# GpSimd's sums and the next x1's statistics in the LayerNorm stretch, keys, values and part of the out-projection in the first chunk

### What does this kernel compute?

```python
x = layernorm(x + mamba(x))              # x: 2 x 2048 tokens x 512, float32
x = layernorm(x + cross_attention(x, ctx_1024, mask))
x = layernorm(x + ffn(x))

# mamba: xz = x @ W_in + b_in; u = silu(xz[:, :1024]); z = xz[:, 1024:]
#        h = h * exp(dt * A) + dt * u * B over 2048 steps, 1024 channels x 16 states
#        out = ((h . C + D * u) * silu(z)) @ W_out + b_out      "out-projection"
# attention: 16 heads of 32; keys = ctx @ wk + b_k, values = ctx @ wv + b_v, ctx has 77 rows per batch
#        softmax(where(mask == 0, -1e9, q . k / sqrt(32))) . v, then @ wo + b_o
# ffn:   hidden = x @ W1 + b1                                   # 2048 wide
#        relu(hidden + gain * sin(theta + 0.1 * hidden)) @ W2 + b2
```

### Which lines change?

In the second stage GpSimd's `o_bias` now waits for the low half of the attention output of the chunk before, and `x1_bias`, `x1_sum` and `x2_bias` follow; before, `x2_bias`, `o_bias` and `x1_sum` came after the scores of the chunk's first tile. VectorE's statistics and normalization of the next x1 move from between the two `probabilities` to the stretch of the other LayerNorms, ahead of `fraction(b, 0)`. ScalarE's square root for them follows the one for the last LayerNorm, and its first `probs_out` comes ahead of `relu(b, 5)`. Chunk 0 gets a list of its own (`first`): keys and values are computed there, not at the end of the first stage; the first x1 is summed by GpSimd at steps 60 and 61 of the last scan chunk; six out-projection tiles use the free PSUM tile `nat` and stand between scores, probabilities and attention; four weight pieces are split in the body of chunk 1. The bodies after the last chunk are merged into one.

```diff
@@ first stage, last chunk, GpSimd; keys_values at steps 60 to 63 is removed from TensorE and ScalarE
-                if s == 32:
+                if s == OUT_AT:
                     pool.wait_ge(s_pj, NC * PIECES)
...
+                if s == 60:
+                    pool.wait_ge(s_first, 32)
+                    pool.wait_ge(s_oe, 2)
+                    nc.gpsimd.tensor_tensor(a["x0"], a["x0"], a["o0"], ALU.add).then_inc(s_fb, 1)
+                if s == 61:
+                    pool.wait_ge(s_fb, 1)
+                    nc.gpsimd.tensor_tensor(a["x0"], a["x0"], x_t[:, 0:1, :].broadcast_to([P, 2, D]), ALU.add)\
+                        .then_inc(a["s_x0"], 1)
@@ second stage, TensorE
+            def first():
+                keys(0)
+                x1_transposed(0, 0)
+                values(0)
+                queries(0)
+                pe.wait_ge(s_kv, 2)
+                scores(0, 0, 0, (0, 1), ())
+                scores(0, 0, 0, (2, 3), ())
+                scores(0, 1, 0, (0, 1), ())
+                keys(1)
+                scores(0, 1, 0, (2, 3), ())
+                values(1)
+                out_projection(0, 0, nat)
+                out_projection(0, 1, nat)
+                probs_t(0, 0, (0, 1, 2, 3))
+                attend(0, 0, 0)
+                out_projection(0, 2, nat)
+                probs_t(0, 1, (0, 1, 2, 3))
+                attend(0, 1, 0)
+                out_projection(0, 3, nat)
+                attention_out(0)
+                out_projection(0, 4, nat)
+                out_projection(0, 5, nat)
@@ second stage, ScalarE, body (its list for chunk 0 splits the weights between these steps)
+                if not late:
+                    weights_high(9)
                 if more:
                     deviation("x1", 0, c + 2)
+                if not late:
+                    act.wait_ge(s_wlo, len(pieces))
...
+                if front:
+                    exps(c, 1)
+                sine(b, 5)
+                hid_out(b, 6)
                 if front:
                     probs_out(c, 0, (0, 1))
-                if back:
-                    hid_out(b, 7)
+                relu(b, 5)
+                sine(b, 6)
+                hid_out(b, 7)
@@ second stage, VectorE, body
                 if late:
                     statistics("w2", 2, d, x2[:, par, :, :])
+                if not late:
+                    for n in range(6, len(pieces)):
+                        weights_low(n)
+                if more:
+                    statistics("x1", 0, c + 1, x1[:, 1 - par, :, :])
                 if front:
                     mask(c)
                 if late:
                     normalize("w2", 2, d, x2[:, par, :, :])
...
+                if more:
+                    normalize("x1", 0, c + 1, x1[:, 1 - par, :, :])
+                fraction(b, 0)
...
-                if more:
-                    statistics("x1", 0, c + 1, x1[:, 1 - par, :, :])
                 if front:
                     probabilities(c, 1)
-                if more:
-                    normalize("x1", 0, c + 1, x1[:, 1 - par, :, :])
@@ second stage, GpSimd, body
+                for m in ops:
+                    y_low(m * NT)
+                if more:
+                    pool.wait_ge(s_avl, c * NT)
+                    o_bias(c + 1)
                 if front:
                     x1_bias(c, par)
-                if back:
-                    pool.wait_ge(s_scp, b_scores(c, front))
-                    x2_bias(c - 1, 1 - par)
                 if more:
                     x1_sum(c + 1, 1 - par)
+                x2_bias(c - 1, 1 - par)
+                for m in ops:
+                    y_low(m * NT + 1)
```

More of the change, by code:

```diff
@@ L648, in evacuate_out @@
                     act.wait_ge(s_zout, 16 * 4 * NC)
[L649 to L662, removed]
+                if i >= 4:
+                    act.wait_ge(s_ost[i % 2], 16 * (i // 2 - 1))
+                nc.scalar.activation(a["o0"][:, i, :] if i < 2 else zs[:, i % 2, :], pj[:, :], ACT.Copy, scale=UNSCALE).then_inc(s_oe, 1)
             first = PLANS[0]
@@ L1035, in load_y @@
             def load_y(i):
[L1036 to L1052, removed]
+                load(y_first[i % 2] if i < OPS_FIRST * NT else y_t[:, :, :], a["y_t"].rearrange("(j p) t -> p j t", p=P)
+                     [:, :, EARLY_OUT * TC + i * P:EARLY_OUT * TC + (i + 1) * P], s_yt[i % 2])
@@ L1056, in load_piece @@
                 load(pieces[n][0], pieces[n][1], s_stage[(n - 2) % 4])
-            def body(c, par, batch, front, back, late, ops, more):
+            def first():
+                load_mask(0, 0)
+                for dst, name in ((b_q, "b_q"), (b_1, "b_1"), (theta, "theta"), (w_re, "w_re"), (w_im, "w_im")):
+                    load(dst[:, :], a[name], s_small)
+                load_y(0)
+                load_y(1)
+                for n, name in enumerate(("b_out", "b_o", "b_2")):
+                    load(rows[:, n, :], a[name].broadcast_to([P, D]), s_rows)
+                for s in range(2):
+                    load(w_out[:, s, :, :], a["w_in_rows"][:, :, 2 * D + s * D:2 * D + s * D + D], s_wout)
+                load_next(0, 0)
+                for n in range(2, 6):
+                    load_piece(n)
+                for i in range(OPS_FIRST * NT):
+                    sp.wait_ge(s_yl, i + 1)
+                    if i + 2 <= OPS_FIRST * NT:
+                        load_y(i + 2)
+                    if i + 6 < len(pieces):
+                        load_piece(i + 6)
+                    store_projection(i)
@@ L1059, in body @@
+            def body(c, par, batch, front, late, ops, more):
                 if more:
-                    if back:
-                        sp.wait_ge(s_rwo, c * NT)
+                    sp.wait_ge(s_rwo, c * NT)
                     load(x1[:, 1 - par, :, :], chunk_rows("x", c + 1), s_xin)
@@ L1075, in body @@
                         i = m * NT + t
-                        if not (isinstance(i, int) and i == (CHUNKS - EARLY_OUT) * NT - 1):
+                        if i < (CHUNKS - EARLY_OUT) * NT - 1:
                             sp.wait_ge(s_yl, i + 1)
                             load_y(i + 1)
[L1079 to L1086, removed]
+                        store_projection(i)
+                if not front:
+                    sp.wait_ge(s_x["w2"], c * NT)
+                    load(chunk_rows("out", c - 1), x2[:, 1 - par, :, :], s_out)
+            all_chunks(sp, first, body)
             sp.wait_ge(s_out, CHUNKS * 16)
@@ L1103, in natural, with x1_transposed @@
                 return last
-            def x1_transposed(c, par, back):
+            def x1_transposed(c, par):
                 pe.wait_ge(s_x["x1"], (c + 1) * NT)
-                if back:
+                if not (isinstance(c, int) and c == 0):
                     pe.wait_ge(s_rwo, c * NT)
@@ L1123, in queries, with out_projection, keys, values @@
                     last.then_inc(s_qp, 1)
-            def out_projection(c, m, t):
-                i = m * NT + t
+            def out_projection(c, i, into):
+                t = i % NT
                 pe.wait_ge(s_yl, i + 1)
-                pe.wait_ge(s_q, (c + 1) * KD)
-                pe.wait_ge(s_oe, i - 1) if not (isinstance(i, int) and i < 2) else pe.wait_ge(s_wout, 32)
-                natural(sps[:, t, :], y16, w_out, NJ, t, 0, NJ).then_inc(s_op, 1)
+                if i == 0:
+                    pe.wait_ge(s_wout, 32)
+                if into is sps:
+                    pe.wait_ge(s_q, (c + 1) * KD)
+                elif i >= 2:
+                    pe.wait_ge(s_oe, i - 1)
+                else:
+                    pe.wait_ge(s_kv, 4)
+                natural(into[:, t, :], y16, w_out, NJ, t, 0, NJ).then_inc(s_op, 1)
+            def keys(batch):
+                if batch == 0:
+                    pe.wait_ge(a["s_kv_loaded"], 16 * (len(a["kv_small_loads"]) + 2))
+                    pe.wait_ge(a["s_ones"], 1)
+                for t in range(KD):
+                    for k in range(KD):
+                        last = mm(nat[:, batch, t * CTX:(t + 1) * CTX], wk[:, k, t * P:(t + 1) * P], ctx_t[:, k, batch, :],
+                                  start=(k == 0), stop=(k == KD - 1))
+                last.then_inc(s_kvp, 1)
+            def values(batch):
+                out = fps[0:CTX, batch, :, :].rearrange("p i t -> p (i t)")
+                for k in range(KD):
+                    mm(out, ctx_t[:, k, batch, :], wv[:, k, :], start=(k == 0), stop=False)
+                mm(out, ones, b_v, start=False, stop=True).then_inc(s_kvp, 1)
             def hidden(b, n):
@@ L1250, in body @@
                     probs_t(c, 1, (0, 1))
-                if back:
-                    second(b, 4, (1,))
+                second(b, 4, (1,))
                 if front:
                     probs_t(c, 1, (2, 3))
-                if back:
-                    second(b, 5, (0,))
+                second(b, 5, (0,))
                 if front:
```

(219 more changed lines are left out.)

337 lines of the change are left out of this document (130 added, 207 removed).

### What does the profiler show before the change?

One profiled execution on the slowest core, in us unless ns is written; L12 is line 12 of the kernel. 1 busy time (PEld: TensorE's weight loads), 2 busy tenths in 40 slices (PEclk: granted clock), 3 DMA queues, 4 the chain that ended last, 5 costly groups with the idle time before them and its releaser, 6 DMA issues. The chain is left out here.

```text
span 3495.7 us, 48928 instructions
## 1 busy us (share of the span) xinstructions
PE 2900.8 (83%) x18996; PEld 1292.6 (37%) x18996; DVE 2765.5 (79%) x3063; ACT 2036.6 (58%) x3638; POOL 1841.8 (53%) x950
## 2 busy tenths in 40 slices
PE   5888889889888898898888857888888887888888
PEld 2222222222222222222222324555555555555565
DVE  3999999999999999999998726655666666666665
ACT  4776676677767766777675423444444444444454
POOL 3788978978879889798799631111111111111100
PEclk8999999999999999999998977999999999899999
DMA  4112111111121111111215261111000000000000
GB/s 141 49 46 64 46 58 46 34 58 52 46 64 46 58 46 34 58 43 55 75 44 167 85 196 32 38 38 38 26 21 25 20 20 20 20 20 20 21 7 13
DMA packets 120534, 173.55 MB, mean 50 GB/s; under 512 B 13297, under 2 KB 48753, under 8 KB 119794
## 3 DMA queue, kind: packets, MB, share of 16 engines
q1 hardware_dynamic: 120306, 170.42, 15.2%
HBM read 101.18 MB, written 67.11 MB: 48 GB/s over the span
## 5 line engine op out<-in xcount | busy, mean ns | idle before, releaser
L811 POOL TENSOR_TENSOR h<-h,c_rep 128x1024 f32<-128x1024 f32 x512 | 1198.6, 2354 | 279.7 <-ACT carry L584 278.9
L744 DVE TENSOR_TENSOR_SCAN h<-r_ps,carry,h 128x512 f32<-128x512 f32 x768 | 947.2, 1284 | 12.6 <-ACT r_ps L578 12.2
L578 ACT ACTIVATE r_ps<-r_ps,decay 128x512 f32<-128x512 f32 x1024 | 631.2, 656 | 358.1 <-PE r_ps L334 357.5
L731 DVE TENSOR_TENSOR h<-u_ps,b_rep 128x1024 f32<-128x1024 f32 x512 | 624.3, 1219 | 61.3 <-PE u_ps L345 60.4
L345 PE MATMUL u_ps<-dtu,spread 32*128 32x512 f16 x2048 | 319.7, 391 | 103.0 <-DVE h L731 102.4
L334 PE MATMUL r_ps<-dt,spread 32*128 32x512 f16 x2048 | 315.3, 387 | 56.8 <-DVE h L744 44.2
L1709 POOL TENSOR_TENSOR x<-x,rows 128x1024 f32<-128x1024 f32 x16 | 40.2, 2511 | 572.5 <-PE sps L1096 572.5
L357 PE MATMUL y_ps<-h,gather 128*32 128x512 f32 x2048 | 287.3, 629 | 55.4 <-POOL h L811 55.4
L744 DVE TENSOR_TENSOR_SCAN h<-r_ps,zero,h 128x512 f32<-128x512 f32 x256 | 315.0, 1278 | 6.9 <-ACT r_ps L578 6.7
L40 PE MATMUL nat<-region,act 128*128 128x512 f16 x512 | 213.4, 417 | 85.4 <-DVE act L1529 85.4
L40 PE MATMUL fps<-x,region 128*128 128x256 f16 x1024 | 279.7, 273 | 2.4 <-issue 2.4
(11 more groups left out here) (234 smaller groups left out, 5882.2 us busy)
## 6 DMA issues: line engine op xcount, KB each, us to landing
u_t_dram<-u SPq DMA_DIRECT2D x16, 1024.0 KB, 4.9
z_t_dram<-zs SPq DMA_DIRECT2D x32, 512.0 KB, 3.0
uz<-u_t_dram SPq DMA_DIRECT2D x64, 256.0 KB, 3.9
uz<-z_t_dram SPq DMA_DIRECT2D x64, 256.0 KB, 4.2
y_t_dram<-y SPq DMA_DIRECT2D x64, 256.0 KB, 2.4
region<-y_t_dram SPq DMA_DIRECT2D x32, 256.0 KB, 3.6
x<-dram_x SPq DMA_DIRECT2D x16, 512.0 KB, 3.7
o_in<-o_dram SPq DMA_DIRECT2D x16, 512.0 KB, 4.6
```

What stands on the lines that cost most here:

```text
L578: nc.scalar.activation(bank, bank, ACT.Exp, scale=decay[:, col:col + 1]).then_inc(s_da, 1)
L731: nc.vector.tensor_tensor(h[:, g % H_GROUPS, o:o + 2, :], u_ps[:, :, :], b_rep[:, c % 2:c % 2 + 1, :].broadcast_to([P, 2, TS]), ALU.mult). ...
L744: nc.vector.tensor_tensor_scan(row, r_ps[:, 2 * (pair % 2) + o, :], row, start, ALU.mult, ALU.add)\
L811: nc.gpsimd.tensor_tensor(rows, rows, c_rep[:, c % 2:c % 2 + 1, :].broadcast_to([P, 2, TS]), ALU.mult)\
```

### How fast was the old version?

| | |
|---|---|
| median of 3 runs | 3502.72 us (lowest 3502.21) |
| profiled execution, own time | 3497.45 us |
| its span | 3495.7 us |
| busy: PE, VectorE, ScalarE, GpSimd | 83%, 79%, 58%, 53% |
| granted TensorE clock, mean | 0.929 of full |
| second stage, 2700 to 2788 us: PE, VectorE, ScalarE, GpSimd busy | 73.67, 59.13, 41.33, 10.06 of 88 us |

### What did the forecast say?

TensorE was taken to carry the second stage's chain, with two waits per body from VectorE and ScalarE. Sum: 3503 - 140 - 12 - 28 + 5 = 3328 us, said as 3330 us, range 3268 to 3410 us.

### Faster or slower?

Faster: a run takes 4.5% less time than it did.

The changed kernel takes 3344.43 us (median of 4 runs, 3341.09 to 3346.39) against 3502.47 us for the kernel before (median of 4): a ratio of 0.9548, 95% interval 0.953 to 0.9567. One of the four executions of the kernel before took 4486.67 us, the others 3501.79 to 3502.72 us; nothing on record says why, and the ratio leaves it out. The profiled execution took 3345.45 us, its span is 3343.7 us.

What follows compares the result with a forecast made beforehand.

Steps and rivals of the forecast that it cites:

- The main cause: Second stage: GpSimd's sums after the scores stretch VectorE's fractions; moving them closes nearly all of TensorE's up to 5.7 us wait.
- The wait for the emptied probabilities: Second stage: TensorE's 6.8 us wait per body for ScalarE mostly closes by moving statistics and square root and emptying earlier.
- The LayerNorm stretch: VectorE takes 3 us more where it idles 4.08 us; overlapping sums may stretch normalizations by about 2 us.
- 10 us in each of 14 bodies: Second stage: of 12 us of TensorE holes per body, 10 are gained, partly by higher clock; 140 us in all.
- 140 less 5: Second-stage bodies: 140 us gained over 14 bodies, less about 5 us given back by four weight pieces left for chunk 1.
- Chunk 0: Start of the second stage, 134 us before: 12 us saved by summing x1 during the scan, about 28 us by earlier scores.
- 12 us for the start: Chunk 0: summing the first x1 during the scan removes 12 us.
- 28 us for the rest: Chunk 0: scores no longer behind six out-projection tiles save about 28 us, net of keys and values.
- The other side: Sums stretch VectorE's LayerNorm work 7 us per body, chunk 0 becomes load-bound: near 3510 us; slower by over 2%: 0.02.

### Why was the prediction right, and which of its steps missed?

The time measured, 3344.4 us, lies 14 us above the 3330 us foretold and inside the range of 3268 to 3410 us. It rested on two waits of TensorE in every body of the second stage: up to 5.7 us for the low half of the first activation unit, and 6.8 us for ScalarE's emptying of the first transposed probabilities.

- **The main cause.** GpSimd's three sums of 128 x 1024 behind the first scores held up VectorE's fractions and the first low half, and TensorE behind them. With the sums put back there, on top of the statistics put back, the kernel went from 3361.4 to 3455.4 us, TensorE's wait for the low half from 4.4 to 85.4 us; with seven eighths of those sums left out in that same place it came back to 3350.1 us. So 94 of the 158 us gained come from where the sums stand, measured with the statistics put back. This step held: the wait of up to 5.7 us per body closed nearly whole (85.4 to 4.4 us in the change itself). The 94 us are 60 us of TensorE's idle time in the second stage (81 us more for this low half, 16 us less for the low half of y in the out-projection) and 34 us of its busy time for the same matmuls, at a granted clock of 0.91 in place of 0.94 there; no run separates the clock. Bodies 6 to 14 alone gained 98.2 us: 74.4 by the sums' place, 5.7 by the statistics' place, and the kernel with both put back was still 18.1 us faster there than the kernel before. What it still has of the change in these bodies is ScalarE's emptying ahead of the relu and smaller moves; no run takes these apart.
- **The wait for the emptied probabilities.** Most of it was expected to go by the next x1's statistics and square root leaving the softmax and by the emptying standing ahead of a relu. This was sized too high: it closed by about half: 6.8 us per body became 0.6 us, but 3.0 us came up at `attend`, where the probabilities meet the values, two attention steps later. The new places of the statistics and of the emptying did little each: undoing only the former costs 17.0 us, undoing only the latter 5.7 us. Undoing the latter keeps 4.1 us of wait per body, in one piece. The two overlap: either alone shortens the same wait (105.2 us in the kernel before with the one at `attend`, 80.6 and 76.3 us with one of the two undone, 68.4 us with both moves).
- **The LayerNorm stretch.** Two microseconds per body were allowed for normalizations stretched by the sums. In the steady bodies they took 1.00 us for two, as before, since the sums had ended. That hangs on the statistics of the next x1 standing ahead of them and waiting for the last but one sum: with the statistics put back alone two normalizations took 2.85 us and an operation on the mask 2.27 us in place of 0.24. What did run beside the sums was `bn_stats` and the low half with one input in PSUM, at their undisturbed times, and the operation on the mask. VectorE's 4.08 us of idle time ahead of the first fraction took up the added 3 us; in its place stands a wait of 2.5 us for `x1_sum`. The first fraction starts 1.3 us after its input was ready, and TensorE has no wait that ends with it.
- **10 us in each of 14 bodies.** This is the step that was mis-sized. Bodies 6 to 14 gained 10.9 us each; bodies 1 to 5, which also hold two out-projection tiles (body 1 the last weight pieces too), gained 4.4 us each. The sum, 98.2 + 21.9 = 120 us, stands against 140 less 5. What was overlooked: the load of the body's second y tile stands in SyncE's list behind a store of finished rows that waits for a normalization on VectorE, and the change had moved the next x1's statistics, with the sums that they wait for, ahead of that normalization. In bodies 2 to 5 the load left 14.7 to 17.1 us after the body's first transposes, in place of 10.6 to 11.0. TensorE's wait for the tile's low half rose from 6.3 us in bodies 1 to 5 to 33.6 us. GpSimd computes that low half behind its sums, but in body 3 it had been idle for 8.1 us by then. With this load issued ahead of the store the kernel took 3316.4 us, 28.0 us less, and bodies 1 to 5 gained 10.5 us each over the kernel before. With the statistics alone put back the wait was still 30.5 us, as the sums then stretched that normalization itself; with statistics and sums both put back the load left 12.5 us after the first transposes and the wait was 14.1 us. Body 1 has no such store: it gained 2.7 us with either order, with 8.6 us of waiting for the low half of y, ahead of which the chain has the next x1's load, sums and statistics.
- **Chunk 0.** 12 us for the start and 28 us for the rest were counted; 30.5 us came in all, so the 28 us were mis-sized too. The first transposes of x1 come 16.9 us earlier, of which 3.3 us because the scan's stage ends sooner; in the traces of the changed kernel and of its variants, whose first stage is the same, these transposes begin anywhere from 2003.8 to 2008.7 us, so these 3.3 us need not come from the change. The rest of chunk 0 gained 13.5 us. The trace shows keys and values on the chain with 26.5 us, and TensorE waiting 11.8 us for `p_t` behind a y load of 7.24 us and a weight piece of 1.89 us in ScalarE's list. That these two ate the difference is read from the trace; no run took them out.
- **The other side.** The case against was that the sums stretch VectorE's LayerNorm work by 7 us per body and chunk 0 becomes bound by its loads, for about 3510 us. The stretch of the fractions themselves was 5.7 us, not 7 (7.5 us in place of 1.8), and giving all gains back makes 3503 us; the 3510 us are no sum of named terms. Neither came: the changed kernel's mask operation grew by 0.3 to 0.6 us in the two bodies read (0.53 and 0.77 us in place of 0.21), and chunk 0 ran shorter than before. The stretch is real all the same: 3.9 us on the mask and the normalizations in the body read with the statistics put back alone.

The sum of the terms as measured between the two traced executions, whose spans differ by a little less than the medians (158.0 us): 30.5 (start and chunk 0) + 21.9 (bodies 1 to 5) + 98.2 (bodies 6 to 14) + 1.4 (end) = 152.0 us, the difference of the spans. Against the forecast that is 8.2 us more in bodies 6 to 14, 23.1 us less in bodies 1 to 5 with the 5 us for weight pieces counted there, 9.5 us less up to chunk 1 and 1.4 us more at the end. That bodies 6 to 14 came so near 10 us each is in part luck: TensorE waited 8.9 us less in each, and the other 2.0 us are its busy time at a granted clock of 0.95 in place of 0.92, which the forecast had not sized.

### What carries over to other kernels?

Look for VectorE operations whose duration differs between executions and ask what GpSimd runs beside the long ones; then put GpSimd's work beside VectorE operations that do not lengthen, here `bn_stats` and the low half with an input in PSUM, even when GpSimd itself is mostly idle. A wait already in the list can keep the rest of VectorE's work out of the sums' way, as the statistics did here; look again when it is moved. When work is moved ahead of an event, look at what else hangs on that event, DMA queues included: a load without any dependence on it can stand behind a store that waits for it, 19.0 us here. A wait that ends in one place may come up two steps later, so count the whole chain and not the row that shrinks.

### What did the runs show of the hardware that was not expected?

The slowing is no sharing of speed. While GpSimd sums 128 x 1024 floats (2.37 to 2.67 us), a VectorE `tensor_scalar` of 128 x 512 floats in SBUF (0.42 us alone) or an operation with two SBUF inputs (0.69 and 0.68 us alone) ends 0.3 to 0.6 us after the sum does: 1.95, 2.71 and 2.82 us. Beside the same sums `bn_stats` stays at 1.28 us for two and the PSUM-to-SBUF low half at 1.23 us. GpSimd lengthens little there (2.37 to 2.67 us), but it can be the one that waits. In body 1 of the changed kernel VectorE splits weights in operations with two SBUF inputs that take 2.29 us undisturbed, and each engine's operation ends about 2.2 us after the one of the other that it ran beside:

```profile
2114.80 3.84 DVE L1528 SCALAR_TENSOR_TENSOR region<-units,region 128x2048 f16<-128x2048 f32 x1 [0.52 <-ACT region L1310]
2116.46 4.39 POOL L1779 TENSOR_TENSOR x<-x,rows 128x1024 f32<-128x1024 f32 x1
```

The Trainium skill, "SBUF — State Buffer", section "Who interferes with whom", says that VectorE and GpSimd share a pair of ports under an exclusive lock, held for a whole instruction, and that an operation with at most one SBUF input outside the two-port modes does not contend. The traces agree: the two operations with two SBUF inputs were blocked until the sum's end, and `bn_stats` and the low half stayed at 1.28 and 1.23 us. The `tensor_scalar` has one SBUF input and was blocked as well (1.95 us in place of 0.42), which by this rule puts it in a two-port mode; no row here shows the mode.
